# An early-fusion transformer block: turned results and router turns interleaved, queries rotated by one, keys 128 columns wide, squares on ScalarE, GpSimd's additions and image copy moved behind VectorE's work

## The diff under test

- `QW` (columns of scores per head) goes from 342 to 343. Of each pair of heads, keys and queries lie in one row of `PW` = 458 columns. The score product reads 128 columns as keys (114 before), and the queries from number 1 to 227 with a zero column behind them; so query 0 comes last, for both halves of the keys, and the one-column product falls away. The bias table is shifted to match, and ScalarE copies the results back in two instructions (one of them one column per group) so that query 0 comes first again.
- TensorE turns the results (`pe_yT`) and the router's input (`pe_x2T`) in alternation, c = 0 first in bank G[0] (G[1] before); each waits for its own bank.
- The first two blocks of the hidden layer (`pe_w1_start`) do all products with the high parts first, then those with the low part.
- The second turn `yq` 1 goes from slot 20 to 19, the next pair's embedding from slot 22 to 23 (m = 1), and one step of m = 0 from 13 to 15.
- The squares of queries and keys, and only they, go from VectorE to ScalarE, into two buffers.
- GpSimd: `residuals` comes after `second_rms` and waits for `xs_done`; `keep_h0` waits for it; the image copy for the pair after next waits until VectorE has ended all its products of probabilities.

```diff
-    QW = S + T
+    QW = S + T + 1
+    PW = 2 * S + 2
...
-        qkT = s1("qkT", [128, 2, H // 2, 2, S], F16)
+        qkT = s1("qkT", [128, 2, H // 2, PW], F16)
...
-            "after": ([("yT", 1), ("wo", 0), ("y2T", 0)], [("yT", 0), ("wo", 1), ("y2T", 1)]),
+            "after": ([("yT", 0), ("wo", 0), ("y2T", 0)], [("yT", 1), ("wo", 1), ("y2T", 1)]),
...
-                keys, queries = qkT[rows, b, pair, 0, :], qkT[rows, b, pair, 1, :]
-                pe.matmul(dst[0:T, hh, 0:S], keys[:, 0:T], queries, start=True, stop=True)
-                last = pe.matmul(dst[0:T, hh, S:QW], keys[:, T:S], queries[:, T:S], start=True, stop=True)
+                columns = qkT[rows, b, pair, :]
+                queries = columns[:, S + 1:2 * S + 1]
+                pe.matmul(dst[:, hh, 0:S], columns[:, 0:128], queries, start=True, stop=True)
+                last = pe.matmul(dst[:, hh, S:QW], columns[:, T:T + 128], queries[:, T - 1:S], start=True, stop=True)
...
             for h, p, y in heads:
-                pe.matmul(y[:, T:S], v1[:, 2 * b + 1, h, :], p[:, S:QW], start=False, stop=False, skip_group_check=True)
-            for h, p, y in heads:
-                last = pe.matmul(y[:, 0:1], v1[:, 2 * b + 1, h, :], v1[:, 2 * b + 1, h, HD:HV], start=False, stop=True,
+                last = pe.matmul(y[:, T - 1:S], v1[:, 2 * b + 1, h, :], p[:, S:QW], start=False, stop=True,
                                  skip_group_check=True)
...
+        def pe_w1_start(part, j):
+
+            pe.wait_ge(mlp_split, 2)
+            highs = [(wp, yp) for wp, yp in PARTS if yp == 0]
+            for m in range(2):
+                for c in range(KC):
+                    if m == 0:
+                        pe.wait_ge(y2_high, KC * j + (c + 1))
+                    for n, (wp, yp) in enumerate(highs):
+                        pe.matmul(hid_bank(m), w1m[:, wp, c, m * 128:(m + 1) * 128], yh[:, yp, c, :],
+                                  start=c == 0 and n == 0, stop=False)
+            for m in range(2):
+                for c in range(KC):
+                    if m == 0:
+                        part.wait_evacuated(pe, "y2T", c)
+                    last = pe.matmul(hid_bank(m), w1m[:, 0, c, m * 128:(m + 1) * 128], yh[:, 1, c, :],
+                                     start=False, stop=c == KC - 1)
+                last.then_inc(hid_made, 1)
...
-        for slot, work in ((17, ("yq", 0)), (20, ("yq", 1))):
+        for slot, work in ((17, ("yq", 0)), (19, ("yq", 1))):
             SLOTS[slot].append(work)
-        for m, steps in ((0, {7: 1, 9: 1, 11: 1, 13: 1, 16: 1, 18: 1}), (1, {22: 1, 24: 1, 26: 1, 27: 1, 29: 1, 30: 1})):
+        for m, steps in ((0, {7: 1, 9: 1, 11: 1, 15: 1, 16: 1, 18: 1}), (1, {23: 1, 24: 1, 26: 1, 27: 1, 29: 1, 30: 1})):
...
-                pe_yT(part, i - 1)
-                pe_x2T(i - 2)
+                for c in range(KC):
+                    pe_yT(part, i - 1, c)
+                    pe_x2T(i - 2, c)
                 pe_wo(part, i - 1)
                 pe_logits(i - 2, range(2))
                 pe_y2T(part, i - 1)
                 pe_logits(i - 2, range(2, NT))
-                for m in range(EARLY):
+                pe_w1_start(part, i - 1)
+                for m in range(2, EARLY):
                     pe_w1(part, i - 1, m)
...
+                    part.wait_evacuated(act, "qk", t)
+                    if part.kind != "first" or t >= 2:
+                        act.wait_ge(qk_summed, NT * j + (t - 1))
+                    act.activation(sqb[:, t % 2, :], qkraw[:, t, :], ACT.Square).then_inc(qk_squared, 1)
...
-                act.copy(yU[:, 2 * bank:2 * bank + 2, :].rearrange("p q s -> p (q s)"),
-                         Y[bank][:, 0:2 * S]).then_inc(y_copied, 1)
+                src = Y[bank][:, 0:2 * S].rearrange("p (q s) -> p q s", q=2)
+                act.copy(yU[:, 2 * bank:2 * bank + 2, 1:S + 1], src)
+                act.copy(yU[:, 2 * bank:2 * bank + 2, 0:1], src[:, :, S - 1:S]).then_inc(y_copied, 1)
...
-            def qk_sums(part, t):
-                part.wait_evacuated(dve, "qk", t)
-                step(dve.tensor_tensor(sqb[:, :], qkraw[:, t, :], qkraw[:, t, :], ALU.mult))
-                step(dve.reduce_sum(ss[:, t, :], sqb[:, :].rearrange("p (h d) -> p h d", d=HD), AX.X))
...
+            def qk_sums(j, t):
+                dve.wait_ge(qk_squared, NT * j + (t + 1))
+                dve.reduce_sum(ss[:, t, :], sqb[:, t % 2, :].rearrange("p (h d) -> p h d", d=HD), AX.X).then_inc(qk_summed, 1)
...
             def iteration(part, i, more=1):
                 first_norm(i)
+                second_rms(i - 1)
+                pool.wait_ge(xs_done, i + 1)
                 residuals(part, i - 1)
-                second_rms(i - 1)
+                wait_standing(pool, hy_done, 2 * i)
                 keep_h0(i)
                 if part.kind != "final":
                     turn_images(i + 1, 1)
                 high_parts_again(i)
                 second_norm(i - 1)
                 if more and part.kind != "final":
+                    wait_standing(pool, probs_done, NG * (i + 1))
                     turn_images(i + 2, 0)
```

More of the change, by code:

```diff
@@ L159, in early_fusion_kernel @@
         qkraw = s1("qkraw", [T, NT, 2 * D])
-        sqb = s1("sqb", [T, 2 * D])
         ss = s1("ss", [T, NT, 2 * H])
         rn = s1("rn", [T, NT, 2 * H])
+        sqb = xs[:, :, :].rearrange("p (k t) d -> p k (t d)", k=2)
         qkp = s1("qkp", [T, NT, 2 * H, HP], F16)
-        qkT = s1("qkT", [128, 2, H // 2, 2, S], F16)
+        qkT = s1("qkT", [128, 2, H // 2, PW], F16)
         v1 = s1("v1", [T, NT, H, HV])
@@ L168, in early_fusion_kernel @@
         mrow = pr[1][0:H, :, :].rearrange("p h q -> p (h q)")[:, 0:S]
-        yU = s1("yU", [128, 4, S])
+        yU = s1("yU", [128, 4, S + 1])
         nwt = s1("nwt", [T, NT * 2 * H])
@@ L178, in early_fusion_kernel @@
         hy, xn2 = stage[0:T, 0, :, :], stage[0:T, 1, :, :]
-        junk = qkT[0:T, 0, :, :, :].rearrange("p c s w -> p (c s w)").bitcast(BF16)[:, 0:NT * D].rearrange("p (t d) -> p t d", d=D)
+        junk = qkraw[:, 0, :].bitcast(BF16).rearrange("p (t d) -> p t d", d=D)
         hT = s1("hT", [128, 2, MC, W], F16)
@@ L189, in early_fusion_kernel @@
         mtmp = hT_words[0:T, :]
-        wqkv_raw = qkT[:, :, :, :, :].rearrange("p b c s w -> p (b c s w)").bitcast(F32)[:, 0:KC * 3 * D].rearrange(
+        wqkv_raw = qkT[:, :, :, :].rearrange("p b c w -> p (b c w)").bitcast(F32)[:, 0:KC * 3 * D].rearrange(
             "p (c n) -> p c n", n=3 * D)
@@ L277, in early_fusion_kernel @@
         qk_scaled, qk_high, qk_copied, qk_normed = sem("qk_scaled"), sem("qk_high"), sem("qk_copied"), sem("qk_normed")
+        qk_squared, qk_summed = sem("qk_squared"), sem("qk_summed")
         scores_done, exp_done, probs_done, pv_done, y_normed = (
@@ L527, in early_fusion_kernel @@
         hid_bank = lambda m: SC[m // 2 % 2][:, m % 2, 0:W]
+        def pe_w1_start(part, j):
[15 more added lines that the diff above has]
+                last.then_inc(hid_made, 1)
         def pe_w1(part, j, m):
-            if m == 0:
-                pe.wait_ge(mlp_split, 2)
             if m == 2:
@@ L536, in pe_w1 @@
                 pe.wait_ge(hid_low_done, MC * j + (m - 3))
[L537 to L546, removed]
+            for c in range(KC):
+                for n, (wp, yp) in enumerate(PARTS):
+                    last = pe.matmul(hid_bank(m), w1m[:, wp, c, m * 128:(m + 1) * 128], yh[:, yp, c, :],
+                                     start=c == 0 and n == 0, stop=c == KC - 1 and n == len(PARTS) - 1)
             last.then_inc(hid_made, 1)
@@ L618, in pe_attention, with pe_yT @@
                     pe_pv(part, j, g // 2, first)
[L620 to L623, removed]
+        def pe_yT(part, j, c):
+            if c == 0:
+                pe.wait_ge(y_normed, 2 * (j + 1))
+            pe_transposes(part, ("yT", c), lambda t: yn[:, t, c * 128:(c + 1) * 128])
         def pe_wo(part, j):
-            for c in range(KC):
-                part.wait_evacuated(pe, "yT", c)
             for b in range(2):
@@ L632, in pe_wo @@
                     for c in range(KC):
+                        if t == 0:
+                            part.wait_evacuated(pe, "yT", c)
                         last = pe.matmul(part.g("wo", b)[0:T, half * D:(half + 1) * D], yT[:, c, t * T:(t + 1) * T],
@@ L641, in pe_y2T, with pe_x2T @@
                 pe_transposes(part, ("y2T", c), lambda t: y2[:, t, c * 128:(c + 1) * 128])
[L643 to L648, removed]
+        def pe_x2T(j, c):
+            if c == 0:
+                pe.wait_ge(xn2_done, j + 2)
+            for t in range(NT):
+                last = pe.transpose(SC[1][:, c, t * T:(t + 1) * T], xn2[:, t, c * 128:(c + 1) * 128], ident[0:T, 0:T])
+            last.then_inc(x2_turned, 1)
         def pe_logits(j, tiles=range(4)):
@@ L783, in _ @@
                 h = k * (H // 2)
-                sp.dma_start(bias_t[:, h:h + H // 2, 0:S],
```

(64 more changed lines are left out.)

## What the kernel has to compute

```python
h = silu(patches @ W1 + b1) @ W2 + b2;  h = concatenate([h, txt], axis=1)
# attention block on layernorm(h), 16 heads of 16
xn = rms_norm(x, ln1_w)
q, k, v = (xn @ Wq), (xn @ Wk), (xn @ Wv)          # q and k: x * rsqrt(sum(x*x) + 1e-6) in each head
bias = rel_bias[bucket(pos[None, :] - pos[:, None])]
attn = (einsum('bqhd,bkhd->bhqk', q, k) + bias) * scale[None, :, None, None]
causal = pos[None, :] - pos[:, None] < 0            # a query sees only the keys before it
attn = softmax(where(causal, attn, -1000000.0))     # so query 0 sees none: all its weights are equal
y = einsum('bhqk,bkhd->bqhd', attn, v) @ Wo + x
h = h + relu(rms_norm(y, ln2_w) @ W1) @ W2 + y
# mixture of 8 experts, each takes its top tokens
scores = softmax(layernorm(h) @ Wr);  G, idx = top_k(scores.T, k);  X_in = xt[idx]
X_e = gelu(X_in @ W1[e] + b1[e]) @ W2[e] + b2[e];  h = h + zeros.at[idx].add(G * X_e)
```

## Baseline

| | before |
|---|---|
| time, median of 3 runs | 3908.82 us (3907.87 to 3909.85) |
| the profiled execution's time | 3911.18 us |
| its span | 3909.4 us |
| PE busy | 3529.1 us, 90% of the span |
| DVE busy | 2686.7 us, 69% |
| ACT busy | 2122.6 us, 54% |
| POOL busy | 1726.4 us, 44% |
| in the stretch 400 to 2100 us: PE, DVE, ACT, POOL busy | 1620.49, 1321.95, 934.08, 609.62 of 1700 us |
| the same stretch: PE's wait for ScalarE's copies of turned queries and keys (L468 <- ACT L1053) | 17.3 us in 24 waits |
| the same stretch: granted TensorE clock | 1.00 |

### Profiler output for the unedited kernel

The page is one execution under the profiler, slowest core; times in us unless marked ns, Lnnn a source line. Parts: engine busy times, 40 slices in busy tenths (PEclk is TensorE's granted clock), DMA queues, the critical chain, the costliest instruction groups (busy, mean ns, idle before and its releaser), DMA issues. The chain is left out here.

```text
span 3909.4 us, 83803 instructions
## 1 busy us (share of the span) xinstructions
PE 3529.1 (90%) x28672; PEld 2260.5 (58%) x28672; DVE 2686.7 (69%) x5563; ACT 2122.6 (54%) x3488; POOL 1726.4 (44%) x1395
## 2 busy tenths in 40 slices
PE   2799999999999999999999983299999999999997
PEld 1466766667666666666666762155555555555554
DVE  3787877878778777787777866865555555655654
ACT  1555555555555555555555552266656666665664
POOL 1234233343333433324333220156666766666666
PEclk9799999999999999999999986599999999999999
DMA  7422323223232232332322205323333332323233
GB/s 131 62 42 46 54 50 52 42 46 54 47 51 46 46 54 44 51 49 46 54 43 49 39 17 141 121 38 68 50 64 49 69 69 46 67 47 66 47 49 45
DMA packets 297487, 219.80 MB, mean 56 GB/s; under 512 B 107846, under 2 KB 284680, under 8 KB 297208
## 3 DMA queue, kind: packets, MB, share of 16 engines
q1 hardware_dynamic: 188562, 155.40, 20.9%
q0 software_dynamic: 107264, 62.29, 10.1%
q10 hardware_dynamic: 1496, 0.01, 0.0%
HBM read 115.76 MB, written 62.74 MB: 46 GB/s over the span
## 5 line engine op out<-in xcount | busy, mean ns | idle before, releaser
L1937 POOL DMA_INDIRECT out_dram<-contrib,idx_cur x256 | 600.0, 2344 | 341.4 <-DVE contrib L1789 230.1
L1760 DVE SCALAR_TENSOR_TENSOR hTs<-hTe,scales,hTs 128x456 f16<-128x456 f32 x514 | 322.5, 686 | 462.8 <-ACT hTs L1235 462.8
L1540 DVE TENSOR_TENSOR pr<-pr,bias_t 114x684 f32<-114x684 f32 x512 | 481.5, 965 | 85.0 <-ACT pr L1094 85.0
L962 PE MATMUL SC<-xgT,ws 128*128 128x456 f16 x2316 | 469.2, 357 | 0.4 <-issue 0.4
L1094 ACT ACTIVATE pr<-SC 114x684 f32<-114x684 f32 x512 | 374.6, 747 | 145.1 <-PE SC L484 145.1
L403 PE MATMUL G<-img,w1t 128*128 128x392 f32 x768 | 344.2, 539 | 73.5 <-DMA img<-turned 56.9
L1881 POOL CAST qkp<-qkraw 114x256 f16<-114x256 f32 x128 | 90.4, 730 | 721.9 <-DVE qkraw L1471 721.9
L1930 POOL DMA_INDIRECT xg<-xn_rows,idx_cur x264 | 306.9, 1163 | 116.7 <-issue 60.3
L962 PEld LDWEIGHTS SC<-xgT,ws 128*128 128x128 f16 x2316 | 227.2, 98 | 221.5 <-issue 3.8
L545 PE MATMUL SC<-yT,w1m 128*128 128x456 f16 x1536 | 321.8, 356 | 18.0 <-DVE yT L1441 17.4
L1235 ACT ACTIVATE hTs<-hTe,scales 128x456 f16<-128x456 f32 x514 | 330.9, 670 | 0.0
(11 more groups left out here) (280 smaller groups left out, 7088.7 us busy)
## 6 DMA issues: line engine op xcount, KB each, us to landing
raw<-in_x_dram SPq DMA_DIRECT2D x192, 196.0 KB, 6.3
img<-turned SPq DMA_DIRECT2D x384, 98.0 KB, 2.8
we<-in_L_ffn_W_dram SPq DMA_DIRECT2D x34, 1024.0 KB, 7.7
out_dram<-stage SPq DMA_DIRECT2D x32, 456.0 KB
xn_rows<-stage SPq DMA_DIRECT2D x32, 456.0 KB
xg<-xn_rows,idx_cur POOLq DMA_INDIRECT x264, 3.6
out_dram<-contrib,idx_cur POOLq DMA_INDIRECT x256, 5.5
bias_by_distance<-pr SPq DMA_DIRECT2D x1, 2429.6 KB, 29.5
```

Of the source, the lines that this page charges most:

```text
L962: last = pe.matmul(RING[bank2(key)][:, 0:W], ws1[eb][:, wp, c, m * 128:(m + 1) * 128], xgT[:, xp, c, :], start=c == 0 and i == 0, stop=c = ...
L1540: dve.tensor_tensor(pr[g % 4][:, :, :], pr[g % 4][:, :, :], bias_t[:, 2 * pair:2 * pair + 2, :], ALU.mult).then_inc(probs_done, 1)
L1760: dve.scalar_tensor_tensor(hTs[:, 1, m, :], hTe[:, m, :], scale_at(scales, 2, e), hTs[:, 0, m, :], ALU.mult, ALU.subtract).then_inc(h_spli ...
L1937: pool.indirect_dma_start(out=out_rows, out_offset=bass.IndirectOffsetOnAxis(ap=idx_cur[k4][:, t:t + 1], axis=0), in_=contrib[k][:, t, :], ...
```

## On the chip

New time over old: 0.9757, so faster.

The kernel after took 3814.03 us (median of 4 runs, 3808.4 to 3816.34), the kernel before 3908.35 us on the same chip. The ratio is 0.9757, with a 95% interval of 0.9745 to 0.977: 2.4% faster, 94 us.

What follows compares the result with a forecast made beforehand. TensorE was taken to pace the first phase, with the second untouched. Savings of 3.1 us a pair less 0.6 for ScalarE gave 2.5 us in each of 31 pairs, 78 us: 3831 us, range 3806 to 3866.

Steps and rivals of the forecast that it cites:

- TensorE paces the pair, and only its own order and waits count: First phase: TensorE busy 1620 of 1700 us, a pair about every 70 us; only its order or waits count.
- The one-column products delay TensorE by 0.14 us a group, 1.1 us a pair: Score products with values: each group of eight delays what follows 0.14 us; dropping eight groups saves 1.1 us a pair.
- Wider keys weigh nothing: Score products: the wider keys, like the one extra column elsewhere, should weigh almost nothing.
- The wait for the bank that VectorE empties last goes, 0.85 us a pair: First turn: it no longer needs VectorE's last-emptied bank, ending waits of 20.3 us in 24 pairs, 0.85 each.
- The hidden layer's start loses 0.6 us because eight products come ahead of the low parts: Hidden layer's start: eight products precede the need for low parts, ending waits of 14.4 us, 0.6 a pair.
- The slots give 0.5 us: Next embedding: starts a slot later, its bank turned a slot earlier, ending waits of 12.5 us, 0.5 a pair.
- The attention gives 0.6 us back through ScalarE: Attention: the wait for ScalarE's copies of turned queries and keys, 17.3 us, absorbs saved time; 0.6 us taken off.
- The squares are a cost on ScalarE; GpSimd's work moves into slack: ScalarE takes four squares and four small copies; GpSimd's additions and copies come about 5 us later, into some slack.
- The strongest way to slower: GpSimd's moved work holds VectorE, squares delay query banks: over 3.5 us late, net loss 1 us a pair, 3940 us; slower 0.04.

## Afterwards

### Why the prediction was right in its time and wrong in its terms

The kernel went from 3908 to 3814 us; 3831 was forecast, with 3806 to 3866 as the range. The main cause of the gain is that TensorE, which paces the first phase, lost waits for the other engines: a pair took 70.11 us before and 67.02 after. Three groups of parts make nearly all of it. GpSimd's new place together with the squares on ScalarE gave 34 us when only these two were put into the kernel before (3877 against 3911 us). The new order of banks and turns is worth 28 us (with it undone alone 3843 us), the new slots 23 us (with them undone alone 3837 us). The rest, the one-column products (6 us alone), the wider keys (3.5 us alone) and the order of the hidden layer (3 us when undone, which is within the spread of its runs), is small. These 34, 28, 23, 6, 3.5 and 3 us make 98 against 94. The lengths of a pair in the traces add up closer: in the same order 0.96, 0.94, 0.72, 0.14, 0.19 and 0.15 us make 3.10, against 3.09. That says that no large part is missing. It doesn't make the parts independent, since some were added to the kernel before while others were taken from the kernel after: GpSimd's move cost 0.15 us a pair alone, and undone in the kernel after it cost 1.96.

- **TensorE paces the pair, and only its own order and waits count.** Right: busy time of VectorE and ScalarE moved by over 70 us each, while TensorE's own stages, 3.09 us a pair shorter, put it 96.5 us ahead by the end of the first phase, of 96.6 us between the spans.
- **The one-column products delay TensorE by 0.14 us a group, 1.1 us a pair.** Wrong in size. With them dropped alone the kernel took 3901.71 against 3907.93 us, 0.2 us a pair (0.14 in its trace). The distance from the start of a group to the next instruction was read as its price. It was the end of the group before it: with the one-column group gone, 0.31 us pass after the start of the 114-column group instead of 0.19 and then 0.14.
- **Wider keys weigh nothing.** Nearly right in time (3.5 us alone, 0.19 us a pair in its trace) and wrong in mechanism: the weight loads fell from about 125 to 94 ns and a score group from 0.29 to 0.26 us, while waits for ScalarE and VectorE took part of it back.
- **The wait for the bank that VectorE empties last goes, 0.85 us a pair.** Right: 0.92 us a pair when undone.
- **The hidden layer's start loses 0.6 us because eight products come ahead of the low parts.** Wrong in mechanism: the wait went for another reason. With the old order of products put back the kernel took 3817 us, and the stage had no wait. With the new order kept and GpSimd's work at its old place TensorE still waited 0.77 us there. What ended the wait is GpSimd's move: its additions had run beside VectorE's scaling (two tiles 2.34 us before, 0.74 after), which made the low parts late. The stage gained 0.95 us: 0.79 by that move (measured with it put into the kernel before), 0.16 by the order. The move gained more than the 0.6 us of waits that the profile lists, as an idle time counts only from the end of the instruction before it.
- **The slots give 0.5 us.** Right in mechanism, low in size: 0.73 us a pair, since the same slots also shortened the wait for ScalarE's copies from 0.75 to 0.42 us, while the one for VectorE's probabilities grew from 0.23 to 0.42.
- **The attention gives 0.6 us back through ScalarE.** Wrong: that wait fell, from 17.3 to 10.9 us in 1700 us, although ScalarE had more to do. What the attention did give back came through VectorE: a new wait of 0.42 us a pair for its probabilities, of which 0.19 go with the slots; for the rest no run shows which part brought it.
- **The squares are a cost on ScalarE; GpSimd's work moves into slack.** This is the step that failed most, and it doesn't show in the total. GpSimd's additions came 4.6 us later in the pair, but its copies only 1.8, and at that place they held VectorE's scaling of `xa` (4.04 us for four tiles, 1.37 before). There was not the slack for that: GpSimd's move alone left the kernel at 3914 against 3910 us. The squares, which VectorE no longer makes (four of 0.69 us a pair), are what pays for it; with them back alone the kernel after took 3857 us, 43 us more.
- **The strongest way to slower** (GpSimd's later work holds VectorE while ScalarE's squares delay the query banks, a loss of 1 us a pair) was in one half a real mechanism: the move held VectorE as it said. Taken alone it cancelled the gain, and the squares' delay of the query banks, its other half, did not appear: the 19.60 us between the turn of xs and the first turn of queries are the same in both kernels.

So the total came out well because errors met, which is luck: 1.0 us too much a pair for the one-column products stood against 0.6 taken off for ScalarE, 0.5 too little for the hidden layer's stage with GpSimd's move and the squares (0.6 against 0.96 and 0.15), 0.2 too little each for the slots and the keys, and 0.1 for the bank: 2.5 us forecast, 3.09 measured.

### What to carry to other kernels

A short instruction's distance to its successor isn't its price: see whether the successor could have started without it, by the same pair of instructions elsewhere or by dropping it once. When a helper engine's work is moved away from a collision, look for what it meets at its new place, and count the slack of the engine it will hold there; the part of a change that frees that engine can be worth more than the move. A collision off the path has to be cleared as well: the last products of probabilities were stretched by the image copy before the change too, without a wait. With all other parts changed and the copy left at its place TensorE waited 0.93 us for them in every pair, as the shorter pair had shifted the products from the last 1.7 us of the copy under 2.7 us of it. And a listed wait is a lower bound: removing 0.6 us of them made the hidden layer's start 0.79 us shorter.

### What the runs showed of the hardware

- VectorE beside GpSimd: one VectorE instruction takes most or all of the stretch, and it ends shortly after GpSimd's. A product of two SBUF tensors, 0.84 us alone, took 3.47 us when it started 0.13 us into a copy of 2.87 us, and 2.44 when it started 1.32 us into one of 3.03: both times it ended 0.73 us after the copy. Of four scalings of f32 from SBUF to SBUF, 0.40 us each, one took 2.95 us beside the same copy and ended 0.15 us after it (with all four 3.91 us instead of 1.37). The copy itself took 2.8 to 3.0 us with and without such a neighbour. An operation with one input in PSUM was not stretched: beside the image copy of the kernel before (1090.35 to 1093.22) those from PSUM with the hidden layer's high parts in SBUF took 0.63 us each, as elsewhere. The Trainium skill, "SBUF — State Buffer", section "Who interferes with whom", says that a VectorE instruction with at most one SBUF input, outside the two-port modes, does not contend with GpSimd, and one with two SBUF inputs contends with a GpSimd instruction that reads SBUF; the 0.63 us beside the copy and the 3.47 us for the product agree with both. The scaling has one SBUF input and was held, so by the first sentence it would have to run in a two-port mode, which no run here shows.
- A f16 weight load of 128 columns took 92 to 95 ns, one of 114 columns 124 to 127 ns.
- A group of eight products of one column cost 0.02 us behind a group of 114 columns, though each is listed with 165 ns.
